# Selective-scan stage: another assignment of steps to ScalarE, GpSimd and VectorE, and three side steps placed later

## The edit

The three lists of steps get other members, with a list of its own for pass 3. `lent` (GpSimd multiplies by C) goes from 17 of 32 steps in every pass to 16 in passes 0 to 2 and 18 in pass 3, 68 to 66 in all. `turned` (ScalarE drives) goes from each even step to 16 chosen ones in passes 0 to 2 (13 in pass 0, before 14) and 18 in pass 3, 62 to 63 in all. Rows of B get a third buffer. The edge decay of pass 3 is computed at slot 27 on GpSimd in place of 25 and its exponential at slot 29 on ScalarE in place of 26; the first x1 is added at slot 10 of pass 3 in place of 9; the RNN starts at slot 12 in place of 11, and the ternary product, its sum and the preloads of the LSTM's gates follow one or two slots later.

```diff
-BACK[3] = {2: 0, 3: 1, 4: 2, 5: 3, 6: 4, 7: 5, 8: 6, 9: 7}
+BACK[3] = {2: 0, 3: 1, 4: 2, 5: 3, 6: 4, 7: 5, 8: 6, 10: 7}
+LENT = (1, 2, 4, 5, 6, 8, 9, 10, 12, 15, 16, 19, 24, 28, 29, 31)
+LENT_LAST = (0, 1, 5, 8, 9, 10, 12, 14, 15, 17, 18, 20, 22, 24, 26, 27, 28, 29)
+TURNED = (0, 1, 3, 5, 7, 8, 10, 11, 13, 15, 19, 25, 26, 27, 28, 30)
+TURNED_LAST = (0, 1, 3, 4, 9, 11, 12, 14, 15, 17, 19, 20, 22, 24, 26, 28, 30, 31)
...
-            if cf == 3 and m == 26:
+            if cf == 3 and m == 29:
                 eng.wait_ge(f_grow, 1)
                 eng.activation(spq[:, 0, :], spq[:, 0, :], ACT.Exp).then_inc(f_grown, 1)
...
                 eng.tensor_tensor(dtu[:, par, :, :], uc[:, par, :, :], dt_[:, par, :, :], ALU.mult).then_inc(f_dtu, 1)
+                if cf == 3:
+                    return
                 eng.wait_ge(f_dtu, cf + 1)
-                if cf == 3:
-                    rates = Aneg[:, DIRS[cf], :].rearrange("p (h n) -> p n h", h=2)
-                    eng.tensor_tensor(grow, rates.unsqueeze(3).to_broadcast([128, NS, 2, B]),
-                                      firsts(dt_[:, par, :, :], cf).unsqueeze(1).to_broadcast([128, NS, 2, B]),
-                                      ALU.mult).then_inc(f_grow, 1)
-                    eng.wait_ge(f_grow, 1)
+                eng.memset(firsts(dt_[:, par, :, :], cf), FAR).then_inc(f_far, 1)
+            elif m == 27 and cf == 3:
+                eng.wait_ge(f_dtu, cf + 1)
+                rates = Aneg[:, DIRS[cf], :].rearrange("p (h n) -> p n h", h=2)
+                eng.tensor_tensor(grow, rates.unsqueeze(3).to_broadcast([128, NS, 2, B]),
+                                  firsts(dt_[:, par, :, :], cf).unsqueeze(1).to_broadcast([128, NS, 2, B]),
+                                  ALU.mult).then_inc(f_grow, 1)
+                eng.wait_ge(f_grow, 1)
                 eng.memset(firsts(dt_[:, par, :, :], cf), FAR).then_inc(f_far, 1)
...
-        BROWS, CROWS = 2, 3
+        BROWS, CROWS = 3, 3
...
-        lent = [g for g in range(ALL) if g % NS in (0, 2, 4, 5, 6, 8, 10, 12, 13, 14, 16, 18, 20, 21, 24, 28, 30)]
+        lent = [g for g in range(ALL) if g % NS in (LENT if g < 3 * NS else LENT_LAST)]
         kept = [g for g in range(ALL) if g not in lent]
-        turned = [g for g in range(4, ALL) if g % 2 == 0]
+        turned = [g for g in range(4, ALL) if g % NS in (TURNED if g < 3 * NS else TURNED_LAST)]
...
-        LAG, RNN_FROM = 2, 11
+        LAG, RNN_FROM = 2, 12
...
-                    elif m == 27:
+                    elif m == 28:
                         ternary(eng, 0)
-                    elif m == 28:
+                    elif m == 30:
                         preload_bias(eng, 0)
-                    if m in (29, 30):
-                        preload_gate(eng, 0, 2 * (m - 29))
-                        preload_gate(eng, 0, 2 * (m - 29) + 1)
+                    if m in (30, 31):
+                        preload_gate(eng, 0, 2 * (m - 30))
+                        preload_gate(eng, 0, 2 * (m - 30) + 1)
...
-                    if n < 2:
+                    if n < 4:
                         eng.wait_ge(f_dtu, c + 1)
...
-                    if (c, m) in ((2, 28), (3, 1)):
+                    if (c, m) in ((2, 30), (3, 1)):
                         carry(c - 2)
...
-                    if (c, m) == (3, 27):
+                    if (c, m) == (3, 29):
                         add_ternary(eng, 0)
```

## What the kernel has to compute

```python
def _mamba(x, ...):                       # once forwards, once on x[:, ::-1]
    uc = _silu(conv(u))
    dt = softplus(x_dbl[..., :DT_RANK] @ Wdt.T + bdt)
    A = -exp(Alog)                        # D_STATE = 32 states for each of 256 channels
    def step(h, ins):
        dA = exp(dt_t[..., None] * A)
        h = dA * h + (dt_t * u_t)[..., None] * B_t[:, None, :]
        y = einsum('bdn,bn->bd', h, C_t)
        return (h, y)
    y = (ys + uc * Dp) * _silu(z)
    return y @ Wout.T
# x1 = x + fuse(layernorm(forwards), layernorm(backwards))
# h  = tanh(h @ Wh + x1 @ Wx + b)         # RNN over time, x2 = x1 + h @ ternary(weight).T
# then an LSTM over time on x2, and the rest of the second layer
```

## The kernel as it stood

| | |
|---|---|
| median of 3 runs | 773.11 us (772.03 to 773.12) |
| profiled execution | 774.27 us, its span 772.5 us |
| PE busy | 633.2 us (82%) |
| VectorE (DVE) busy | 587.1 us (76%) |
| ScalarE (ACT) busy | 451.3 us (58%) |
| GpSimd (POOL) busy | 434.6 us (56%) |
| mean granted TensorE clock | 0.765 of full speed |

### Profiler output for the unedited kernel

How to read it: one execution, slowest core, us unless ns; L and a number is a source line. 1 busy time by engine, 2 the same in 40 slices (tenths; PEclk the granted TensorE clock), 3 DMA queues, 4 the chain that set the end, 5 groups by cost and what they waited for, 6 DMA issues and landing times. The chain is left out here.

```text
span 772.5 us, 15285 instructions
## 1 busy us (share of the span) xinstructions
PE 633.2 (82%) x5416; PEld 498.9 (65%) x5416; DVE 587.1 (76%) x1542; ACT 451.3 (58%) x1120; POOL 434.6 (56%) x367
## 2 busy tenths in 40 slices
PE   7999588688786878867777788989989999898664
PEld 4333366475565655556656687979878888887653
DVE  4433899899998999987989987435676666767666
ACT  2525789977899988996797861343333333333221
POOL 0650699998999989998998963000303213030323
PEclk9999799889999999999889987555555555555555
DMA  9101233222332223321232320000000000000000
GB/s 358 56 0 48 83 119 111 91 69 73 118 117 83 72 88 101 116 83 68 70 109 73 106 69 0 2 3 2 2 3 5 5 3 6 2 6 1 6 5 8
DMA packets 21851, 45.13 MB, mean 58 GB/s; under 512 B 2448, under 2 KB 3600, under 8 KB 21392
## 3 DMA queue, kind: packets, MB, share of 16 engines
q1 hardware_dynamic: 21776, 44.16, 17.3%
HBM read 43.10 MB, written 1.05 MB: 57 GB/s over the span
## 5 line engine op out<-in xcount | busy, mean ns | idle before, releaser
L1200 PE MATMUL PS<-cf,hC 128*128 128x128 f32 x1024 | 149.8, 294 | 19.1 <-POOL hC L1357 11.5
L1200 PEld LDWEIGHTS PS<-cf,hC 128*128 128x128 f32 x1024 | 126.9, 153 | 48.2 <-POOL hC L1357 18.9
L1357 POOL TENSOR_TENSOR hC<-p,Crow 128x1024 f32<-128x1024 f32 x46 | 108.9, 2369 | 23.7 <-DVE p L1397 23.7
L1137 PE MATMUL PS<-hp,Wh 128*128 128x8 f16 x2540 | 92.5, 170 | 29.8 <-DVE hp L1856 28.6
L1137 PEld LDWEIGHTS PS<-hp,Wh 128*128 128x128 bf16 x2540 | 85.3, 106 | 46.8 <-DVE hp L1856 44.1
L1820 ACT ACTIVATE gt<-PS 128x32 f32<-128x32 f32 x128 | 25.3, 198 | 144.1 <-PE PS L1137 135.2
L1397 DVE TENSOR_TENSOR_SCAN p<-PS,mid 128x1024 f32<-128x1024 f32 x44 | 100.4, 2285 | 11.6 <-ACT PS L1279 7.3
L1327 POOL TENSOR_TENSOR mid<-dtu,Brow 128x1024 f32<-128x1024 f32 x43 | 102.8, 2390 | 5.6 <-DVE dtu L592 5.6
L1279 ACT ACTIVATE PS<-dt,Aneg 128x512 f32<-128x512 f32 x132 | 85.5, 680 | 20.9 <-DVE p L1397 11.3
L1397 DVE TENSOR_TENSOR_SCAN p<-mid,PS 128x1024 f32<-128x1024 f32 x42 | 95.3, 2269 | 0.7 <-ACT mid L1279 0.4
L1294 ACT ACTIVATE p<-dtuT,p 128x256 f32<-128x256 f32 x186 | 80.4, 498 | 0.0
(11 more groups left out here) (331 smaller groups left out, 1320.2 us busy)
## 6 DMA issues: line engine op xcount, KB each, us to landing
Crow<-rows_bc SPq DMA_DIRECT2D x68, 256.0 KB, 3.2
Brow<-rows_bc SPq DMA_DIRECT2D x66, 256.0 KB, 3.2
p<-pack SPq DMA_DIRECT2D x1, 4133.0 KB, 17.0
cb<-conb SPq DMA_DIRECT2D x1, 1184.0 KB, 19.3
p<-pack SPq DMA_DIRECT2D x1, 1024.0 KB, 7.8
p<-pack SPq DMA_DIRECT2D x1, 528.5 KB, 3.8
rows_bc<-dtr SPq DMA_DIRECT2D x4, 128.0 KB, 3.1
y<-res SPq DMA_DIRECT2D x8, 64.0 KB, 1.6
```

The source lines that it names most:

```text
L1137: mm = eng.matmul(into(g), Wh3[:, i, g * 128:(g + 1) * 128], hp[:, (t - 1) % 2, part, :], start=False, stop=True, skip_group_check=True)
L1200: mm = eng.matmul(PS[:, YB[q], at:at + 128], hC[g % RING][:, h, (2 * q + b) * 128:(2 * q + b + 1) * 128], ident, start=(n == 0 and at == 0 ...
L1357: eng.tensor_tensor(hC[g % RING], hst[g % RING], Crow[:, j % CROWS, :].unsqueeze(1).to_broadcast([128, 2, HALF]), ALU.mult)\
```

## Forecast, written ahead of the run

VectorE was taken to set the pace, with gain only from its idle gaps: 773 us, less 14 us of gaps closed, plus 2 us for two more products, gives 761 us, 80% range 752 to 770.

## On the chip

Faster: a run takes 2.3% less time than it did.

The changed kernel takes 754.61 us (753.36 to 755.26) against 772.66 us before on the same chip: a ratio of 0.9769, 95% interval 0.9752 to 0.9786, 18 us less. Its profiled execution has a span of 752.7 us. The scan stage accounts for it: from the first scan to the first instruction of the LSTM it lasts 373.1 us in place of 393.0 us, while the LSTM stage has 295.2 us and had 295.5 us.

A forecast was written before the change was run, and what follows sets the result against it.

The forecast's parts named there:

- What sets the pace: Scan stage, four passes: VectorE sets the pace, busy 43.58 of 47 us, so gain comes only from its idle gaps.
- 23 us of named gaps: VectorE in the scan stage: 11 us of gap groups in passes 0 to 2 plus about 12 us of other gaps.
- 60% of them, 14 us: Scan stage: the share of the 23 us of gaps expected back from the change, 14 us.
- the gaps of 1.18 and 1.59 us: Before two scans in passes 0 to 2, released by ScalarE's decay; with gaps around them about 3.7 us a group.
- GpSimd's drives out of all slots where it computes dt: The new tables were said to keep GpSimd's drives out of its dt slots; no size of its own.
- the waits for the edge decay (2.82 us), x1 (2.45 us) and the ternary sum (2.02 us): Passes 2 and 3: waits counted, with other gaps there, in about 12 us that can be had.
- Two more products on VectorE: VectorE gains two products, 2.2 us more, while GpSimd loses three operations of 2.37 us in all.
- The strongest rival: Steps 25 to 28, all ScalarE's: 4.1 against 3.3 us a slot, 10 us lost, kernel 775 us; slower 0.08.

## Afterwards

### Why the prediction was right in its direction and range, and where its reasons missed

**Main cause.** Through passes 0 to 2 two engines that feed VectorE had, at neighbouring slots, more work than VectorE. By an estimate from the durations in the timelines it was ScalarE by some 6 us over slots 13 to 21, where softplus and a drive in every second slot meet, and GpSimd by some 8 us over slots 21 to 25, where four operations for dt meet drives and products. Each scan needs a decay of ScalarE, and in every second slot a drive of GpSimd, so relief of one engine leaves VectorE waiting for the other. The new lists of drives and of products take most of both excesses out at once. Two sets of runs show it. With side work left out of the kernel before and its lists untouched (dt is wrong then, the rest of the program the same), ScalarE's alone gave 773.2 us (ratio 0.9997), GpSimd's alone 772.1 us (0.9982), both 764.3 us (0.9888). With one list of the changed kernel put back at a time, the old drive list gave 771.5 us and the old product list 773.3 us; with both lists new and only the side steps old it took 757.1 us. The gain of 18 us over 772.7 us is thus some 15.5 us of the two lists together, and little or nothing of either alone.

**How much of it the two excesses explain.** Leaving side work out of both engines gave 9 us, half of the gain. Passes 0 to 2 together lasted 296.5 us before, 289.5 us with both engines lightened and 285.2 us in the changed kernel. Pass 3, which has lists of its own in the changed kernel, lasted 94 to 96.5 us in the kernels with the old lists and at least one engine's work whole, 93.5 us with both lightened, 92.6 and 93.1 us with one list put back, 90.8 us with the side steps put back and 87.8 us in the changed kernel. So 6 to 9 us of the gain lie in pass 3. They come with both new lists too, but which of the two excesses, or which other order of work, set that pass was not taken apart and stays open.

**What sets the pace.** The prediction said that VectorE sets it and that a gain can only come out of its idle gaps. That held: VectorE's busy time in the four passes went from 362.8 to 363.5 us, its idle time from 29.8 to 9.8 us.

**How much of the gaps closes.** The prediction took 23 us of named gaps and expected 60% of them, 14 us. 20 us of idle time closed, of 29.8 us, in two executions that are 19.6 us apart where the medians are 18 us apart. This is the term that made the forecast, 761 us, 6 us too slow: the gaps that it counted were short by 7 us, and of all idle time two thirds went. It had left out the two waits for GpSimd's first drives of pass 0, 1.48 and 1.21 us, of which one of 1.46 us is left, and VectorE's wait before the first LSTM instruction, which fell from 3.55 to 1.64 us. So the total came out within the range by a share of 60% that had no working behind it, and in part from gaps that the prediction did not have.

**Who ends the gaps.** The prediction read the gaps of 1.18 and 1.59 us as ScalarE's, and that is so: the decay that each of these scans reads ended 0.03 to 0.04 us before it, its drive over 3 us earlier. What it had wrong is what follows: it gave ScalarE's relief about half of the gaps in all, without asking what else was full there. Taking some 2.5 us a pass off ScalarE shrank these two gaps to one of 0.8 us and gained nothing, as a gap of 2.6 us (3.7 us in pass 2) appeared four slots later. Its row in pass 1 named ScalarE again, wrongly: the decay that the scan reads was done at 258.3 us, VectorE was free at 258.6 us, and GpSimd's drive landed at 261.1 us, just before the scan started at 261.2 us. With GpSimd's work left out as well this gap was 0.6 us. A releaser in a trace is a guess at who ended a wait; the ends of all the inputs that the instruction reads settle it. The Trainium skill, Perfetto Trace Analysis, Sequencer Loop, has each engine's sequencer read one instruction after the other and each engine instruction wait for its semaphores. The trace agrees: GpSimd, without a gap from 240.2 to 263.5 us, began that drive at 258.8 us, when the operation for dt ahead of it in its program ended. The prediction also had GpSimd's drives out of all slots where it computes dt; one is left there, that of step 24 in slot 22.

**The side steps.** The prediction counted the waits for the edge decay (2.82 us), x1 (2.45 us) and the ternary sum (2.02 us) as what moving them would save. With both new lists and the side steps in their old slots, x1 waited 0.5 us and the ternary sum 0.2 us, and the edge decay cost VectorE 1.4 us (ScalarE 2.4 us in place of 5.5 us); the kernel took 757.1 us, 2.5 us over the full change, and the two ratios' intervals overlap. Moved alone in the kernel before they made it no faster (775.5 us, ratio 1.0033). So most of these waits were the lateness of earlier work and not the placement of the step. The later edge decay has a price too: in the changed kernel PE waits 2.1 us for the carried edge (the last states of pass 2, scaled for pass 3), a scan 1.5 us for PE, and pass 2 is 1.0 us longer than with the step in its old slots.

**Two more products on VectorE.** The prediction priced them at 2.2 us; VectorE's busy time in the passes rose by 0.7 us in all. The durations of its instructions, summed, rose by 2.0 us, from 376.6 to 378.6 us, near to that price. Busy time counts an overlap once, and an instruction that follows another without a gap overlaps it by some 0.09 us (a scan lasts 2.29 us and the next instruction starts 2.20 us behind it). With some 16 gaps fewer that is an estimate of 1.4 us, the rest of the difference.

**The strongest rival.** The prediction's case for a slower kernel held that four steps in a row driven by ScalarE would cost 0.8 us each, 10 us in three passes. The gaps there add up to 1.05 us in pass 1 (0.16, 0.38 and 0.51 us) and 1.5 us in pass 2. ScalarE enters those slots ahead of VectorE, since its load in slots 13 to 21 is now below VectorE's, so its excess of a few slots is spent from that lead. That lead is argued from the sums of work and was not run by itself.

**Contention as a cause.** Less overlap of GpSimd and VectorE could have made either faster. It didn't: a scan from PSUM and SBUF took 2285 ns before and 2278 ns after, GpSimd's product 2369 and 2368 ns. The Trainium skill, GPSIMD Engine Reference, Specifications, has VectorE contend with GpSimd for SBUF where a VectorE instruction has two SBUF inputs or is in a 2-port mode. The scans take one of their inputs from PSUM, and the trace agrees as far as it goes.

**Not tried:** the third buffer for rows of B by itself. It was there in both kernels with one list put back, which took 771.5 and 773.3 us, so it brings nothing close to 18 us alone; what it adds under both new lists is open. Nor were the lists of pass 3 tried apart from those of passes 0 to 2.

### What to carry to other kernels

In a pipeline with a fixed order on each engine, add up each feeding engine's work over stretches of neighbouring slots and compare it with the pacing engine's; a stretch in excess can cost time even where the whole pass is balanced. The sum tells where to look; it did not rank these kernels by time. Where two engines have such stretches, lightening one looks useless (0 and 1.4 us here, 9 us for both), so test them together before dropping an idea. A wait at a side step may be no more than the lateness of what came before: close the big gaps first, then look at it again. And before a named releaser is believed, look up when each input of the waiting instruction was ready.

### What the runs showed of the hardware that was not expected

Nothing new in the durations: a scan of 128x1024 took 2.2 us from start to start and GpSimd's product 2.37 us in every kernel, whatever ran beside them. The same product took VectorE 1.19 us with C read from PSUM. The Trainium skill, GPSIMD Engine Reference, has about 2.5 cycles an element as the floor of a two-input operation (section 2.1, Instruction dispatch) and a clock of 1.2 GHz (Specifications). For 1024 elements that is an estimate of 2.13 us, and the measured 2.37 us is 11% above it.
